# Column transforms in three chunks of 128 channels for two images, and smaller transfers around the convolution

## The chip, the core and the metric

The kernel runs on one core of a Trainium2 chip. The metric is device time in microseconds (us) of one execution. A core has TensorE (PE; its weight loads are listed apart as PEld), VectorE (DVE), ScalarE (ACT), GpSimd (POOL) and SyncE (SP, which issues all transfers here), each with its own instruction stream; they meet at semaphores.

## The reference, cut to what matters

The input is 16 images of 64 x 64 pixels with 96 channels. Three layers follow one another; the second holds one half of the change.

```python
def _L1_attn_ref(x, w1, ..., r, i, rb, ib, w2, ...):
    h = relu(bn1(x @ w1.T))                  # 96 -> 192 channels, 4096 tokens
    X = fft(h, axis=tokens, norm='ortho')
    rd, idg = diagonal(r), diagonal(i)
    xr = relu(X.real * rd - X.imag * idg + rb)
    xi = relu(X.imag * rd + X.real * idg + ib)
    y = ifft(xr + 1j * xi, axis=tokens, norm='ortho').real
    return bn2(y @ w2.T)                     # 192 -> 96 channels
```

Before it stands a convolution layer (group norm, resampling to a 96 x 96 grid, 96 to 384 channels, a polynomial, back to 96, resampling down, residual), and after it a quantised feed-forward layer.

## The kernel before, in words

Four functions run one after the other, with a barrier of all engines between them: `conv_layer`, `attention_rows`, `attention_columns` and `finish`. They hand their results over in device memory (`t1`, `rows`, `cols`). The 4096-point transform of a token line is split in row transforms of 64 points (`attention_rows` and `finish`) and column transforms of 64 points with the twiddles inside the matrices (`attention_columns`). A real input leaves 33 row bins.

**attention_columns.** The 16 images are 8 pairs; a step treats one group of 7 or 6 bins (`KB = [7, 7, 7, 6, 6]`) of one image, so a pair has 10 steps and the function 80. The 192 channels are two halves (u) of 96. Per step:

- `frequencies` (L1244): for each half and bin one float32 matmul, the image's rows as stationary operand of 96 columns, the bin's matrix `fwd` as moving operand of 128 columns, into `px`.
- ACT `spectrum` and `negative` and DVE `combine`, on 96 partitions: per half, ACT writes `a2` (L1305), `b` (L1307), `e` (L1308) and `neg` (L1317); DVE writes `top` (L1365), `minus` (L1368), `plus` (L1371) and the two parts of `f` (L1374, L1380). `px` of a half is free again after `plus`.
- `narrow` (L1256): per bin two matmuls, `f` stationary (96 rows x 128 columns), `w2` moving (96 columns), into `pw`; ACT copies `pw` to `g` (L1324).
- `columns` (L1268): per bin one matmul of the bin's matrix `back` with 96 columns of `g`, into `pq`; DVE copies `pq` to `q` (L1395) and SP stores it (L1205).

Each float32 matmul stands in the trace as two LDWEIGHTS and two MATMUL. PE's order in a step is frequencies of step t+1, narrow of t, columns of t-1. SP loads a whole image of a pair at once (L1197: two transfers of 1,536 KB), into one of two places of `a`; ahead of the first loads come eight transfers of weights (L1209).

**conv_layer.** Each image takes 24 grid steps on PE: `widen` (L461 to L466), `narrow` (L480), and, where their turn comes, `columns_up` (L449), `columns_down` (L493) and `rows_down` (L504); in the second image of a pair also `rows_up` (L439: 40 matmuls of 64 rows, 64 columns and 48 moving columns) of the next pair at every odd step from 1. SP's queue holds in this order, per image: the load of the next pair's x (L259, one transfer of 3 MB, in a pair's first image only), the last `send` (L292) and `load_z` (L301) of the image before, its `store` to `t1` (L282: two transfers of 768 KB, once all six parts of the residual sum at steps 6 to 11 are done), two sends, `load_res` (L273: two transfers of 768 KB, once the store has landed), then load_z and sends in turn. POOL reorders x by channel in 16 parts (L359, one a step from `REORDER_AT`), and DVE takes group statistics of a part (L667, one a step from `STATS_AT`).

An example of where weights' columns and partitions come from, in `frequencies`:

```python
last = nc.tensor.matmul(px[0:C, u, bank, col:col + 128], a[:, image, slot(at + j), C * u:C * (u + 1)],
                        fwd[:, at + j, :], start=True, stop=True)
```

## Time and profile before

| what | value |
|---|---|
| median of 3 runs | 3584.1 us (3566.78, 3584.86, 3584.1) |
| profiled execution | 3570.94 us, span 3569.1 us |
| mean granted TensorE clock | 0.971 |
| busy shares of the span | PE 91%, PEld 75%, DVE 67%, ACT 57%, POOL 34% |
| first matmul of the column stage | at 2463 us |
| last copy of the column stage | at 3052 us |

### The profile page before, as it was taken

How to read it: one execution, taken by the hardware profiler on the slowest of the kernel's cores; microseconds unless marked ns; L12 is line 12 of the kernel's file. 1: busy time of each engine (PE TensorE's matmuls, PEld its weight loads, DVE VectorE, ACT ScalarE, POOL GpSimd, SP SyncE). 2: the span in 40 equal slices, each digit the busy share in tenths (PEclk: the TensorE clock that was granted, in tenths of full speed). 3: DMA queues.
4: the chain of work that ended last, by engine and by line, in shares of the span. 5: the costliest groups of instructions: out<-in, count | busy, mean ns of one | idle time of the engine just before them, and what ended most of it. 6: DMA issues, size and time to landing. Idle time of an engine off the chain costs nothing. (4 is left out here: it accounts for less than half of the span.)

```text
span 3569.1 us, 104762 instructions
## 1 busy us (share of the span) xinstructions
PE 3258.7 (91%) x40024; PEld 2685.9 (75%) x40024; DVE 2375.7 (67%) x5670; ACT 2049.0 (57%) x3393; POOL 1220.4 (34%) x1274
## 2 busy tenths in 40 slices
PE   6999999999999999999999499996999999677776
PEld 5888888878888778788888377775999999433333
DVE  3645546546456455465455388985888888699998
ACT  3545545545555445455455155554677767588887
POOL 4424424324344244243333155550000000255555
PEclk9999999999999999999999699998999999999998
DMA  2434454354345334443454545545656654986652
GB/s 81 72 61 89 70 88 102 50 107 82 58 79 91 67 83 69 82 105 49 73 83 75 169 163 201 196 168 125 138 128 129 132 125 103 194 192 150 153 125 63
DMA packets 324802, 389.68 MB, mean 109 GB/s; under 512 B 184614, under 2 KB 292362, under 8 KB 318986
## 3 DMA queue, kind: packets, MB, share of 16 engines
q1 hardware_dynamic: 324362, 383.65, 48.9%
q8 instruction: 296, 4.85, 0.6%
q14 instruction: 144, 1.18, 0.1%
HBM read 220.01 MB, written 163.58 MB: 107 GB/s over the span
## 5 line engine op out<-in xcount | busy, mean ns | idle before, releaser
L611 ACT ACTIVATE c_lin<-c_ph,c_coef 128x384 f32<-128x384 f32 x1152 | 721.1, 671 | 647.4 <-PE c_ph L466 644.1
L710 DVE TENSOR_TENSOR c_s<-c_lin,c_ph 128x384 f32<-128x384 f32 x1152 | 638.8, 555 | 532.3 <-ACT c_lin L611 526.1
L480 PEld LDWEIGHTS c_pv<-c_w,c_s 128*64 128x64 f32 x13824 | 592.3, 138 | 97.4 <-issue 97.3
L480 PE MATMUL c_pv<-c_w,c_s 128*64 128x96 f32 x13824 | 664.7, 251 | 0.0
L377 POOL CAST c_x_hi<-c_xn 96x384 fp32r<-96x384 f32 x384 | 193.5, 504 | 1168.4 <-ACT c_xn L603 1167.1
L461 PE MATMUL c_ph<-c_x_hi,c_w_hi 97*128 97x384 f32 x1152 | 433.6, 376 | 10.5 <-issue 9.1
L603 ACT ACTIVATE c_xn<-c_px,c_shift,c_rstd 96x384 f32<-96x384 f32 x384 | 254.9, 664 | 283.4 <-PE c_px L449 282.3
L466 PE MATMUL c_ph<-c_x_lo,c_w_hi 97*128 97x384 f32 x1152 | 394.2, 342 | 6.6 <-issue 6.5
L379 POOL TENSOR_TENSOR c_x_lo<-c_xn,c_x_hi 96x384 fp32r<-96x384 f32 x384 | 386.6, 1007 | 30.8
L462 PE MATMUL c_ph<-c_x_hi,c_w_lo 97*128 97x384 f32 x1152 | 391.8, 340 | 0.0
L461 PEld LDWEIGHTS c_ph<-c_x_hi,c_w_hi 97*128 97x128 f32 x1152 | 219.5, 191 | 154.0 <-issue 129.2
L1244 PE MATMUL m_px<-fwd,m_a 128*96 128x128 f32 x2112 | 246.1, 274 | 29.8 <-DMA m_a<-rows 27.9
L1244 PEld LDWEIGHTS m_px<-fwd,m_a 128*96 128x96 f32 x2112 | 235.0, 164 | 30.8 <-issue 28.5
L730 DVE COPY c_u<-c_pe 128x384 f32<-128x384 f32 x192 | 107.1, 558 | 225.1 <-PE c_pe L493 216.3
L1256 PE MATMUL m_pw<-m_w,m_f 96*128 96x96 f32 x2112 | 247.0, 274 | 0.8 <-DVE m_f L1380 0.8
L1256 PEld LDWEIGHTS m_pw<-m_w,m_f 96*128 96x128 f32 x2112 | 242.1, 192 | 1.0 <-DVE m_f L1380 1.0
L493 PE MATMUL c_pe<-c_v,c_down_w 128*64 128x192 f32 x2304 | 229.6, 334 | 14.4 <-issue 13.3
L1579 POOL TENSOR_TENSOR f_tn<-f_tn,f_z 128x384 f32<-128x384 f32 x128 | 165.4, 1292 | 210.8 <-DVE f_z L1807 210.8
L462 PEld LDWEIGHTS c_ph<-c_x_hi,c_w_lo 97*128 97x128 f32 x1152 | 221.1, 192 | 0.0
L466 PEld LDWEIGHTS c_ph<-c_x_lo,c_w_hi 97*128 97x128 f32 x1152 | 220.4, 191 | 0.6 <-POOL c_x_lo L379 0.6
L1561 POOL MEMSET f_power<- 128x8 f32 x1 | 0.1, 110 | 632.3 <-POOLq L1135 632.3
L719 DVE TENSOR_TENSOR c_v<-c_pv,c_const_v 128x288 f32<-128x288 f32 x384 | 174.1, 453 | 51.0 <-PE c_pv L480 51.0
(131 smaller groups left out, 5819.9 us busy)
## 6 DMA issues: line engine op xcount, KB each, us to landing
rows<-r_seg SPq DMA_DIRECT2D x64, 768.0 KB, 3.2
m_a<-rows SPq DMA_DIRECT2D x32, 1536.0 KB, 18.3
zt<-c_u SPq DMA_DIRECT2D x384, 96.0 KB, 3.3
c_z<-zt SPq DMA_DIRECT2D x96, 384.0 KB, 6.2
c_xl<-in_x SPq DMA_DIRECT2D x8, 3072.0 KB, 10.5
c_res<-in_x SPq DMA_DIRECT2D x32, 768.0 KB, 8.1
t<-c_res SPq DMA_DIRECT2D x32, 768.0 KB, 7.8
r_t<-t SPq DMA_DIRECT2D x32, 768.0 KB, 7.9
```

The costliest lines, as they stand in the source:

```text
L377: nc.gpsimd.tensor_copy(x_hi[0:C, i % XS, :], xn[0:C, i % 2, :]).then_inc(hi_ready, 1)
L379: nc.gpsimd.tensor_tensor(x_lo[0:C, i % XS, :], xn[0:C, i % 2, :], x_hi[0:C, i % XS, :].bitcast(F32), ALU.subtract).then_inc(lo_ready, 1)
L461: nc.tensor.matmul(out, w1_hi[:, chunk], x_hi[:, i % XS, :], start=True, stop=False)
L462: nc.tensor.matmul(out, w1_lo[:, chunk], x_hi[:, i % XS, :], start=False, stop=False)
L466: nc.tensor.matmul(out, w1_hi[:, chunk], x_lo[:, i % XS, :], start=False, stop=True).then_inc(h_full, 1)
L480: last = nc.tensor.matmul(pv[SIDE * half:SIDE * (half + 1), i % 2, C * j:C * (j + 1)], s[:, i % 2, m, at:at + SIDE], w2[:, m, :], start=(m ...
L493: last = nc.tensor.matmul(pe_[SIDE * (r % 2):SIDE * (r % 2 + 1), to:to + 2 * C], down_w[:, n, :], v[:, at:at + 2, j, :], start=(j == GRID ...
L603: nc.scalar.activation(xn[0:C, i % 2, :], px[0:C, i % 2, 0:BN], ACT.Identity, bias=shift[:, par, b:b + 1], scale=rstd[:, par, b:b + 1]).th ...
L611: nc.scalar.activation(lin[:, m, :], ph[:, m, 0:BN], ACT.Identity, bias=coef[:, m, 1:2], scale=coef[:, m, 2:3]).then_inc(lin_ready, 1)
L710: nc.vector.tensor_tensor(s[:, i % 2, m, :], lin[:, m, :], ph[:, m, 0:BN], ALU.mult).then_inc(h_free, 1)
L1244: last = nc.tensor.matmul(px[0:C, u, bank, col:col + 128], a[:, image, slot(at + j), C * u:C * (u + 1)], fwd[:, at + j, :], start=True, st ...
L1256: last = nc.tensor.matmul(pw[:, j // 4, C * (j % 4):C * (j % 4 + 1)], f[:, t % 2, u, j, :, :], w2[:, u, :], start=(u == 0), stop=(u == U - 1))
```

## The change

In the column stage a step now treats both images of a pair. Their 2 x 192 = 384 channels lie side by side in `a` and are three chunks of 128 rows; chunk 1 holds the last 64 channels of the first image and the first 64 of the second. A group is the 7 or 6 bins of both images: 40 groups of 3 chunks. `frequencies` loads 128 columns of weights per chunk and bin; all of ACT's and DVE's elementwise work is on 128 partitions. `narrow` runs in two parts (s = 0, 1) over half of the group's bins; an image takes one matmul with all 128 rows (chunk 0 or 2) and one with 64 rows of chunk 1, the two images on alternate halves of the rows. `columns` has 192 moving columns, both images, in four parts (k = 0 to 3); DVE copies parts 0 and 1 out and ACT parts 2 and 3. ACT's and DVE's copies stand between the elementwise instructions of a chunk. SP loads one group for both images in four transfers, five groups ahead, and stores a group in two; the first group's load comes before the weights, which are now 23 transfers. Three loop passes hold two pairs each, where seven held one.

In the convolution x is loaded in 4 parts, residual input and store go in 3 parts of each half, the parts at other places of SP's queue, and POOL's reordering starts at step 7 for 6.

```diff
-    REORDER_AT, STATS_AT = 6, 8
+    REORDER_AT, STATS_AT = 7, 8
+    XPIECES, RPIECES = 4, 3
+    STORE_F = NR // RPIECES
...
+            def load_x(p, piece):
+                at = slice(ROW // XPIECES * piece, ROW // XPIECES * (piece + 1))
+                sp.dma_start(xl[:, at], x_pair[bass.ds(p, 1), :, at].rearrange("o p n -> (o p) n")).then_inc(x_loaded, 16)
...
+                    load_x(p + 1, 0)
                 if not first:
                     send(pp, pb_, ND - 1)
                     load_z(pp, pb_, ND // 2 - 1)
+                if b == 0 and more:
+                    for piece in range(1, XPIECES):
+                        sp.wait_ge(v_free, NB * n + piece + 1)
+                        sp.sem_inc(begun, 1)
+                        load_x(p + 1, piece)
+                if not first:
+                    for piece in range(RPIECES):
+                        store(pp, pb_, piece)
                 for x in range(2):
                     send(p, b, x)
...
-                load_res(p, b, first)
+                load_res(p, b, 0, first)
                 for k in range(1, ND // 2):
                     load_z(p, b, k - 1)
                     for x in range(2 * k, min(2 * k + 2, ND - 1)):
                         send(p, b, x)
+                    if k < RPIECES:
+                        load_res(p, b, k, first)
...
+    QUADS = {7: [2, 2, 2, 1], 6: [2, 2, 1, 1]}
+    NQ = 4
...
+    CHUNKS = 3
+    GROUPS_ = U * NB
+    STEPS = CHUNKS * GROUPS_
+    AHEAD = 2 * CHUNKS + 1
+    REST = CH - 128
...
+        spans = [(0, 0, 128, 0), (1, 0, REST, 128), (1, REST, 128, 0), (2, 0, 128, REST)]
+        PRE = [(gamma2[:, :], wide("L1_attn_bn2_gamma")), (shift2[:, :], wide("L1_attn_bn2_mean")),
+               (beta2[:, :], wide("L1_attn_bn2_beta"))]
+        for u, first, end, channel in spans:
+            PRE.append((w2[first:end, u, :], w["L1_attn_w2_t"][channel:channel + end - first, :]))
+            for tile, name in ((r, "L1_attn_r_diagonal"), (i_, "L1_attn_i_diagonal"), (rb, "L1_attn_rb"), (ib, "L1_attn_ib")):
+                PRE.append((tile[first:end, u:u + 1], column(name, channel, channel + end - first)))
...
+            def load(it, G):
+                rows = rows_in[bass.ds(U * it + G // NB, 1), :, :].rearrange("o r n -> (o r) n")
+                at, end = slot(AT[G % NB]), slot(AT[G % NB] + KB[G % NB])
+                for n in range(2):
+                    for half in range(2):
+                        first = SIDE * n + SLOTS * half
+                        sp.dma_start(a[SIDE * half:SIDE * (half + 1), at:end, CH * n:CH * (n + 1)],
+                                     rows[first + at:first + end, :].rearrange("r (w c) -> w r c", c=CH))\
+                            .then_inc(a_loaded[G % NB], 16)
...
+                sp.wait_ge(x_full, STEPS * it + CHUNKS * (G + 1))
+                sp.sem_inc(begun, 1)
+                load(it, G + NB)
...
+                sp.wait_ge(early_ready, 2 * GROUPS_ * it + 2 * G + 2)
+                sp.sem_inc(begun, 1)
+                sp.wait_ge(late_ready, 2 * GROUPS_ * it + 2 * G + 4)
...
+            load(0, 0)
             for tile, source in PRE:
+            for G in range(1, NB):
+                load(0, G)
+            for G in range(2):
+                load_next(0, G)
+            with sp.Fori(0, PAIRS // U - 1) as it:
+                for G in range(2, GROUPS_ + 2):
+                    load_next(it, G)
+                    store(it, G - 2)
...
...
+            def frequencies(it, c):
+                G, u = c // CHUNKS, c % CHUNKS
+                if u == 0:
+                    pe.wait_ge(a_loaded[G % NB], 64 * (U * it + G // NB) + 64)
+                pe.wait_ge(px_read, STEPS * it + c + 1)
+                pe.sem_inc(begun, 1)
+                for j in range(KB[G % NB]):
+                    (bank, col), at = where(j), AT[G % NB] + j
+                    last = nc.tensor.matmul(px[:, c % 2, bank, col:col + 128], a[:, slot(at), 128 * u:128 * (u + 1)],
+                                            fwd[:, at, :], start=True, stop=True)
+                last.then_inc(x_full, 1)
+            def narrow(it, G, s):
+                if s == 0:
+                    pe.wait_ge(f_ready, STEPS * it + CHUNKS * (G + 1) + 2)
+                pe.wait_ge(g_ready, 2 * (GROUPS_ * it + G) + s + 1)
+                pe.sem_inc(begun, 1)
+                spans = [(n, jj, at - AT[G % NB]) for jj, at in enumerate(half_bins(G, s)) for n in range(2)]
+                for x, (n, jj, j) in enumerate(spans):
+                    nc.tensor.matmul(pw[:, n, C * jj:C * (jj + 1)], f[:, G % 2, 2 * n, j, :, :], w2[:, 2 * n, :],
+                                     start=(x < 2), stop=False)
+                for x, (n, jj, j) in enumerate(spans):
+                    rows = slice(REST * n, REST * (n + 1))
+                    last = nc.tensor.matmul(pw[:, n, C * jj:C * (jj + 1)], f[rows, G % 2, 1, j, :, :], w2[rows, 1, :],
+                                            start=False, stop=(x >= len(spans) - 2))
...
+            def columns(it, G, k):
+                pe.wait_ge(g_ready, 2 * (GROUPS_ * it + G) + k // 2 + 2)
+                if k < 2:
+                    pe.wait_ge(late_ready, 2 * (GROUPS_ * it + G) + k + 1)
+                else:
+                    pe.wait_ge(early_ready, 2 * (GROUPS_ * it + G) + k - 1)
+                pe.sem_inc(begun, 1)
+                for position in bins(G, k):
+                    jj = position - half_bins(G, k // 2)[0]
+                    to = 2 * C * (slot(position) - slots_of(G, k)[0])
+                    last = nc.tensor.matmul(pq[:, k % 2, to:to + 2 * C], back[:, position, :], g[:, k // 2, jj, :, :],
+                                            start=(position != 1), stop=(position != 0))
...
+            def step(it, c, more, first):
+                G, u = c // CHUNKS, c % CHUNKS
+                if c + 1 < STEPS or more:
+                    frequencies(it, c + 1)
+                for k in range(2):
+                    if u == 0 and 0 <= G - 2 and (more or G - 2 < GROUPS_):
+                        columns(it, G - 2, k + 2)
+                if u > 0 and 0 <= G - 1 and (more or G - 1 < GROUPS_):
+                    narrow(it, G - 1, u - 1)
+                for k in range(2):
+                    if u == 2 and 0 <= G - 1 and (more or G - 1 < GROUPS_):
+                        columns(it, G - 1, k)
...
+                real, imag = halves(c)
+                nc.scalar.activation(a2[:, c % 2, 0:n, :], real, ACT.Identity, bias=rb2[:, u:u + 1], scale=r2[:, u:u + 1])
+                between(0)
+                nc.scalar.activation(b[:, c % 2, 0:n, :], imag, ACT.Abs, scale=i_[:, u:u + 1]).then_inc(b_ready, 1)
+                between(1)
+                nc.scalar.activation(e[:, c % 2, 0:n, :], real, ACT.Identity, bias=ib[:, u:u + 1], scale=i_[:, u:u + 1])\
+                    .then_inc(e_ready, 1)
+            def negative(it, c):
+                n = KB[c // CHUNKS % NB]
+                act.wait_ge(minus_ready, STEPS * it + c + 1)
+                act.wait_ge(f_ready, STEPS * it + c + 1)
...
+            def keep_narrow(it, G, s):
+                act.wait_ge(w_full, 2 * (GROUPS_ * it + G) + s + 5)
+                act.wait_ge(q_full, NQ * (GROUPS_ * it + G) + 2 * s + 2)
...
+            def keep_columns(it, G, k):
+                if k == 2:
+                    act.wait_ge(q_stored[G % NB], 32 * (U * it + G // NB) + 32)
+                act.wait_ge(q_full, NQ * (GROUPS_ * it + G) + k + NQ + 1)
...
+            def step(it, c, more, first):
+                G, u = c // CHUNKS, c % CHUNKS
+                def between(k):
+                    if u == 0 and k == 0 and 0 <= G - 2 and (more or G - 2 < GROUPS_):
+                        keep_narrow(it, G - 2, 1)
+                    if u == 1 and 0 <= G - 2 and (more or G - 2 < GROUPS_):
+                        keep_columns(it, G - 2, k + 2)
...
+            def combine(it, c, between):
...
+                dve.wait_ge(b_ready, count + 1)
...
+                dve.wait_ge(e_ready, count + 1)
...
+                between(0)
+                dve.wait_ge(f_ready, count + 1)
+                dve.sem_inc(begun, 1)
...
+                between(1)
+                if u == 0:
+                    dve.wait_ge(w_full, 2 * (GROUPS_ * it + G) + 2)
+                dve.wait_ge(top_ready, count + 2)
...
+            def imaginary(it, c):
...
+                dve.wait_ge(px_read, count + 3)
+                dve.wait_ge(neg_ready, count + 1)
+                dve.sem_inc(begun, 1)
...
+            def keep_columns(it, G, k):
+                if k == 0:
+                    dve.wait_ge(q_stored[G % NB], 32 * (U * it + G // NB) + 32)
+                dve.wait_ge(q_full, NQ * (GROUPS_ * it + G) + k + NQ + 1)
+                dve.sem_inc(begun, 1)
...
+            def step(it, c, more, first):
+                G, u = c // CHUNKS, c % CHUNKS
+                def between(k):
+                    if u == 0 and 0 <= G - 2 and (more or G - 2 < GROUPS_):
+                        keep_columns(it, G - 2, k)
+                if c < STEPS or more:
+                    combine(it, c, between)
+                else:
+                    between(0)
+                    between(1)
+                if c and (c - 1 < STEPS or more):
+                    imaginary(it, c - 1)
+            everywhere(dve, step)
```

## Rows read from the trace of the kernel before

**Rows 1.** Windows: busy us of each engine, clock, DMA share, GB/s; ten column steps.

```profile
2545.81:2618.21 72.40, 72.40 (x659) 72.40 (x659) 62.94 (x124) 50.82 (x101) 0.00 (x0) 1.00 0.60 129
```

**Rows 2.** Timeline, column stage, one step on PEld and the next one's start.

```profile
2702.63 2.65 PEld L1244 LDWEIGHTS m_px<-fwd,m_a 128*96 128x96 f32 x24
...
2705.23 3.21 PEld L1256 LDWEIGHTS m_pw<-m_w,m_f 96*128 96x128 f32 x28
...
2708.36 1.64 PEld L1268 LDWEIGHTS m_pq<-m_g,back 128*128 128x128 f32 x14
...
2709.92 2.65 PEld L1244 LDWEIGHTS m_px<-fwd,m_a 128*96 128x96 f32 x24
```

**Rows 3.** Timeline of PEld elsewhere: convolution, then the row stage (with its PE row).

```profile
767.23 1.52 PEld L480 LDWEIGHTS c_pv<-c_w,c_s 128*64 128x64 f32 x36 [0.25 <-issue]
...
768.87 0.76 PEld L449 LDWEIGHTS c_px<-c_up,c_y1a 64*96 64x96 f32 x16
...
2426.80 1.28 PEld L992 LDWEIGHTS r_ph<-r_w,r_tt 97*128 97x128 f32 x8
2426.90 1.47 PE L992 MATMUL r_ph<-r_w,r_tt 97*128 97x192 f32 x8
```

**Rows 4.** Lines by shape, column stage: busy us, mean ns, idle before.

```profile
L1308 ACT ACTIVATE m_e<-m_px,m_ib,m_i 96x448 f32<-96x448 f32 x96 | 69.3, 722 | 0.0
...
L1368 DVE SCALAR_TENSOR_TENSOR m_minus<-m_px,m_r,m_e 96x448 f32<-96x448 f32 x96 | 65.0, 677 | 0.0
...
L1307 ACT ACTIVATE m_b<-m_px,m_i 96x448 f32<-96x448 f32 x96 | 60.0, 625 | 0.0
...
L1324 ACT ACTIVATE m_g<-m_pw 128x384 f32<-128x384 f32 x80 | 37.6, 470 | 3.8 <-PE m_pw L1256 3.8
...
L1395 DVE COPY m_q<-m_pq 128x384 f32<-128x384 f32 x64 | 35.1, 549 | 5.2 <-PE m_pq L1268 5.2
```

**Rows 5.** Waits of PE in the convolution (60 to 1975 us): total, times, longest.

```profile
PE c_pe L493 <- issue: 13.3, 4, 3.6
...
PE c_px L439 <- issue: 9.0, 6, 2.0
PE c_ph L466 <- issue: 6.5, 3, 2.4
```

**Rows 6.** Timeline, convolution: SP's store and residual load, and a gap of PE.

```profile
704.21 1.14 SPq L282 DMA_DIRECT2D t<-c_res  x2
...
718.41 1.22 SPq L273 DMA_DIRECT2D c_res<-in_x  x2
...
730.60 0.91 PE L493 MATMUL c_pe<-c_v,c_down_w 128*64 128x192 f32 x4 [3.56 <-issue]
```

**Rows 7.** DMA queues in 718.5 to 727 us: packets, MB, share of 16 engines.

```profile
q1 hardware_dynamic: 307, 1.70, 90.9%
```

**Rows 8.** DMA queues in 727 to 729 us.

```profile
q8 instruction: 1, 0.02, 4.3%
```

**Rows 9.** Windows of 50 us, convolution: first and last of seven with those waits.

```profile
200.00:250.00 50.00, 47.12 (x818) 38.10 (x815) 22.66 (x42) 23.42 (x41) 12.07 (x16) 0.98 0.44 85
...
1700.00:1750.00 50.00, 46.71 (x735) 39.87 (x733) 20.95 (x42) 23.40 (x42) 12.09 (x16) 0.93 0.63 97
```

**Rows 10.** Timeline, start of the column stage: weights, image loads, folding, first matmul.

```profile
2439.77 0.36 SPq L1209 DMA_DIRECT2D m_w<-in_L_attn_w  x1
...
2443.56 19.12 SPq L1197 DMA_DIRECT2D m_a<-rows  x4
...
2446.64 0.16 DVE L1357 TENSOR_SCALAR m_rb<-m_rb 96x2 f32<-96x2 f32 x1
...
2463.01 5.20 PE L1244 MATMUL m_px<-fwd,m_a 128*96 128x128 f32 x28 [27.95 <-DMA m_a<-rows]
```

**Rows 11.** Timeline, end of the convolution: last store, first transfer of the row stage.

```profile
2007.14 1.11 SPq L282 DMA_DIRECT2D t<-c_res  x2
...
2016.55 0.36 SPq L927 DMA_DIRECT2D r_t<-t  x1
```

More of the change, by code:

```diff
@@ L329, in _ @@
             load_z(PAIRS - 1, 1, ND // 2 - 1)
-            store(PAIRS - 1, 1)
-            sp.wait_ge(t1_stored, 32 * IMAGES)
+            for piece in range(RPIECES):
+                store(PAIRS - 1, 1, piece)
+            sp.wait_ge(t1_stored, 32 * RPIECES * IMAGES)
         @block.gpsimd
@@ L1166, in attention_columns @@
         folded = sem("folded")
-        a_loaded = [sem(f"a_loaded{n}") for n in range(2)]
-        a_read = sem("a_read")
+        begun = sem("begun")
+        a_loaded = [sem(f"a_loaded{n}") for n in range(NB)]
         x_full = sem("x_full")
@@ new lines, in _ @@
+            for G in range(2):
[4 more added lines that the diff above has]
+                    store(it, G - 2)
+            for G in range(2, GROUPS_ + 2):
+                if G < NB:
+                    load_next(PAIRS // U - 1, G)
+                store(PAIRS // U - 1, G - 2)
+            for n in range(NB):
+                sp.wait_ge(q_stored[n], 32 * (PAIRS + 1))
@@ L1223, in _, with everywhere @@
         @block.gpsimd
         def _(pool):
-            pool.sem_inc(a_read, 2)
-            for n in range(2):
-                pool.sem_inc(q_stored[n], 16 * NB)
+            for n in range(NB):
+                pool.sem_inc(q_stored[n], 32)
+        def everywhere(engine, step):
+            for c in range(AHEAD):
+                step(0, c, True, True)
+            with engine.Fori(0, PAIRS // U - 1) as it:
+                for c in range(AHEAD, AHEAD + STEPS):
+                    step(it, c, True, False)
+            for c in range(AHEAD, AHEAD + STEPS):
+                step(PAIRS // U - 1, c, False, False)
@@ L1233, in _ @@
             pe.wait_ge(folded, 2)
-            def frequencies(p, t):
-                image, at, n = (t // NB) % 2, AT[t % NB], KB[t % NB]
-                if t % NB == 0:
-                    pe.wait_ge(a_loaded[image], 32 * (p + t // STEPS) + 32)
-                for u in range(U):
-                    pe.wait_ge(px_read, U * STEPS * p + U * t + u + 1)
-                    for j in range(n):
-                        bank, col = where(j)
-                        last = nc.tensor.matmul(px[0:C, u, bank, col:col + 128], a[:, image, slot(at + j), C * u:C * (u + 1)],
-                                                fwd[:, at + j, :], start=True, stop=True)
-                    last.then_inc(x_full, 1)
@@ L1248, in narrow @@
-            def narrow(p, t):
-                n = KB[t % NB]
-                pe.wait_ge(f_ready, U * STEPS * p + U * (t + 2))
-                pe.wait_ge(g_ready, STEPS * p + t + 1)
-                for j in range(n):
-                    for u in range(U):
-                        last = nc.tensor.matmul(pw[:, j // 4, C * (j % 4):C * (j % 4 + 1)], f[:, t % 2, u, j, :, :],
-                                                w2[:, u, :], start=(u == 0), stop=(u == U - 1))
-                last.then_inc(w_full, 1)
@@ L1260, in columns @@
-            def columns(p, t):
-                at, n = AT[t % NB], KB[t % NB]
-                pe.wait_ge(g_ready, STEPS * p + t + 2)
-                pe.wait_ge(q_ready, STEPS * p + t + 1)
-                for j in range(n):
-                    to, position = slot(at + j) - slot(at), at + j
-                    last = nc.tensor.matmul(pq[:, to // 4, C * (to % 4):C * (to % 4 + 1)], back[:, position, :],
-                                            g[:, t % 2, j, :], start=(position != 1), stop=(position != 0))
-                last.then_inc(q_full, 1)
@@ L1272, in iteration @@
-            def iteration(p, more):
-                for t in range(1, STEPS + more):
-                    if t + 1 < STEPS or more:
-                        frequencies(p, t + 1)
-                    narrow(p, t)
-                    columns(p, t - 1)
-            for t in range(2):
-                frequencies(0, t)
-            narrow(0, 0)
-            with pe.Fori(0, PAIRS - 1) as p:
-                iteration(p, True)
-            iteration(PAIRS - 1, False)
-            columns(PAIRS - 1, STEPS - 1)
+            def frequencies(it, c):
[9 more added lines that the diff above has]
+                last.then_inc(x_full, 1)
@@ L1288, in _ @@
+            frequencies(0, 0)
+            everywhere(pe, step)
         @block.scalar
```

290 lines of the change are left out of this document (123 added, 167 removed).

## The prediction

> **What bounds the kernel now.** Two stretches matter, and for each I read the windows first (is PE ever idle?), then the timeline of one period (what does PE do in it?), then the waits.
>
> In the column stage the windows answer at once: ten steps take 72.40 us, in which PE and its weight loads are both busy for 72.40, at clock 1.00; DVE works for 62.94 and ACT for 50.82 [rows 1]. The stage's steady part is 8 such windows, 579 us. PE is the bound, and the timeline gives the price of each of its instructions, as the distance from one group's first load to the next group's: 24 of `frequencies` in 2.60 us, so 0.108 each; 28 of `narrow` in 3.13, 0.112; 14 of `columns` in 1.56, 0.111 [rows 2]. As a test: 264, 264 and 132 of them in ten steps make 72.7 us against 72.40. Note that 96 moving columns cost no less than 128: with 128 columns of weights the loads set the pace.
>
> In the convolution PE is busy nearly always too, but in the second image of each pair it stops inside a block of matmuls, where no semaphore stands: 4, 6 and 3 waits called "issue", 28.8 us in all [rows 5]. The timeline puts them behind SP's two large bursts: store at 704.21, residual load at 718.41, PE standing until 730.60 [rows 6]. In the 8.5 us of that load the DMA queue q1 moved 1.70 MB and the 16 engines were taken for 90.9% [rows 7], and no packet of the instruction queue appears; one lands in the 2 us behind it [rows 8]. So PE seems to have run out of instructions while their packet stood behind the burst. After these stops the clock is lower: the seven windows of 50 us that hold or follow them lie below 1.00, by 0.02 to 0.10, 0.41 together [rows 9], and since a stretch at the lower level does half its work, that is 0.41 x 50 = 20.5 us. Up to 49 us are to be had here.
>
> **The column stage after, on PE.** A group of 7 bins for both images replaces two steps.
>
> - `frequencies`: 3 chunks x 7 bins x 2 instructions = 42 where there were 56. Weights are now 128 columns and moving ones 128; neither row has both. 0.108 (moving 128) is the lower end, 0.117 (1.64/14 with the last load's end) the upper [rows 2]; I take 0.112: 4.70 us.
> - `narrow`, 128 rows: 28 at 0.112 = 3.14.
> - `narrow`, 64 rows: 28 more, the images on alternate halves of the rows. The nearest row is L449, also 64 rows on alternate halves with alternate banks: 16 loads of 96 columns in 0.76, 0.048 each, against 0.108 to 0.112 for whole rows, so two run side by side. Ends: 0.048, and 0.112 if nothing overlaps. I take 0.060 for 128 columns: 1.68. Going from one kind of tile to another costs 0.12 (the 36 of L480 end at 768.75, L449 starts at 768.87) [rows 3]; four such changes per group, 0.48.
> - `columns`: 14 with 192 moving columns. L992 moves 192 at 128 columns of weights: 8 in 1.28 us on the loads, 1.47 on the matmuls [rows 3]; 0.160 to 0.184, I take 0.160, the steady pace: 2.24.
>
> Sum 12.24 us. For 6 bins the same terms are 36, 24, 24, 12 instructions: 4.03 + 2.69 + 1.44 + 0.48 + 1.92 = 10.56. Three groups in five have 7 bins, so 11.57 on average; two steps were 14.48 [rows 1].
>
> The changes of tile deserve a second look. The Trainium skill, TensorEngine Tiling (Array Packing), section Tiling Modes, has it that changing the tiling mode drains TensorE. The bracket of L480, which follows whole-array matmuls, shows 0.25 us [rows 3]; at that price the four changes would be 1.0 us, and the total 21 us higher.
>
> **The stall that the order brings.** All copies now stand between elementwise instructions, on both engines. After `narrow` part 1, PE has parts 0 and 1 of `columns` (8 x 0.16 = 1.28) and the next chunk's `frequencies` (14 x 0.112 = 1.57): 2.85 us. Then it wants part 2, which needs the bank of part 0 copied out. That copy comes after ACT's copy of `narrow` (576 elements, about 0.63 by 0.470 for 384), `b` 0.625, `e` 0.722, DVE's `minus` 0.677, and is itself 0.549 [rows 4]: 3.20 us. Stall about 0.4. Part 3 waits for the next copy: `plus` (as `minus`, 0.677) and 0.549 make 1.23, beside 0.64 of part 2: about 0.5. So 0.9 per group, 12.45 with it, and 40 groups make 498 us against 579: **81 us less**. Ends: without a stall 0.9 x 40 = 36 us more, 117 in all; and nothing, the gain eaten by longer stalls (below).
>
> What lies beside PE fits: elementwise work falls to three quarters of the instructions (120 chunks for 160), so DVE is at most 62.94 x 0.75 = 47 us per pair, ACT 50.82 x 0.75 + about 4 for its share of the copies = 42, against 62 of PE [rows 1]. `px` of a chunk is free after `a2` (as `e`), `b`, `e`, `minus` and `plus`, 3.4 us [rows 4], and wanted again a chunk later, some 4 us. SP's loads are five groups, some 60 us, ahead. The semaphore counts called `begun` I cost at nothing.
>
> **Start of the stage.** Eight weight transfers take 3.79 us of SP's time, 0.47 each; PE waits until 2463.01 for a whole image [rows 10]. After: the first group's four loads are 6/32 of the present ones, which take 19.12 for four, so 3.6 us; then 23 x 0.47 = 10.8; then 3.2 us from the last issue to the end of folding (2446.80) and 0.3 for its extra instructions. 2457.7: **5 us less**; ends 8 less, 6 more.
>
> **The convolution.** Bursts of 1.5 MB become three of 0.5 MB, ten us apart since they follow the residual parts and sends. A packet that waits behind one of them waits about 3 us for 8; the longest stop is 3.6 [rows 5], so nearly all should go. I take 80% of 49: **39 us less**; ends 49 less, and 5 more if SP's longer queue (8 more transfers per image, some 4 us of 120) delays sends. x in four parts waits for the image's first steps and is complete by step 5, before POOL's step 7; statistics now follow POOL by one step. At the end the last store is a third: of the 9.4 us between it and the next stage [rows 11] **4 less**; ends 7 and 0. At the start three more transfers on SP ahead of the weights: 1.4 **more**.
>
> Sum: -81 -5 -39 -4 +1 = -128 from the profiled execution's 3571: 3443. That execution lies 13 us below the median and 8 below the mean of the three runs; I add 7: **3450**.
>
> **Rivals.**
>
> - The 64-row matmuls don't overlap: 0.112 for 0.060, without the 0.48 for changes: 0.9 us a group more, 36 in all: 3486. Against it L449's row.
> - The elementwise chain sets the pace: three chunks now pass in a row through ACT and DVE with copies between, and a stall of 2.9 for 0.9 us per group eats the loop's gain: 3531. For it: both engines' copies sit on the path; against: their sums leave a quarter free.
> - Smaller transfers change nothing, as PE's stops come from `rows_up`, 160 instructions in a burst, and not from the DMA queue: 3489. The Trainium skill, DMA: Bandwidth & Descriptors, section Queues, rings and completion order, says that each DMA engine takes turns between its queues packet by packet; by that rule an instruction packet would never stand behind a whole burst, and this rival would hold. Against it stand the empty 8.5 us and the packet right after them [rows 7, 8].
> - Slower: the same starving moves into the column stage, where SP now issues four loads and two stores in every group. A stop like 3.56 us [rows 6], with half as much again for the clock, is 5.3 us in each of 40 groups: 3450 + 212 = 3662. It decides from 128/40 = 3.2 us per group. Against it: loads of 1,536 KB run there today, DMA at 0.60, and PE does not stop once [rows 1].
>
> **Numbers.** Forecast 0.60, no overlap 0.13, chain 0.08, nothing in the convolution 0.14, slower 0.05. The range: down to 3400 (no stall, all 49 us), up to 3520, which takes in the first and third rival and half of the second. A measurement of this kernel tells 0.5%, 18 us, from no change. Faster 0.92: all but the last rival and the case in which the second and third come together (3570), 0.03; slower 0.05.
>
> **What will show it.** In the column stage a pair in about 62 us, PE's loads of 64 rows at 0.06, two short gaps of PE before `columns` parts 2 and 3, waiting for DVE's copy; first matmul near 2457 less what the convolution saved; in the convolution no "issue" waits in L493, L439 and L466, and those windows at clock 1.00. The forecast is wrong if PE shows gaps above 2 us per group, or if the convolution's stops stay although its bursts are short.

## The result, and the profile after

The changed kernel takes 3456.2 us (median of 4 runs, 3453.0 to 3457.3), the kernel before 3576.8 in the same session: a ratio of 0.9663, with a 95% interval of 0.963 to 0.9695. The forecast was 3450. The profiled execution has a span of 3451.2 us against 3569.1, and the two traces, read at the first instruction of each stage, say where the 117.9 us between them lie (between the last `columns_down` and the last `rows_down` stand another 25.1 us, the same in both):

| stretch | before | after | difference | forecast |
|---|---|---|---|---|
| convolution, to the last `columns_down` | 1979.3 | 1935.7 | -43.5 | -39 +1 |
| its tail: last `rows_down` to the row stage | 12.2 | 7.1 | -5.1 | -4 |
| row stage | 423.2 | 423.1 | -0.1 | 0 |
| column stage, its start to the first matmul | 23.2 | 18.9 | -4.4 | -5 |
| column stage, first matmul to the last stage | 592.7 | 532.9 | -59.8 | -81 |
| last stage | 513.4 | 508.4 | -5.0 | 0 |

The loop of the column stage gave a quarter less than the sum had it; the convolution a little more. The 5 us of the last stage, which the change doesn't touch, are put down to nothing: in the other profiled runs whose last stage was the same it took 508.1 to 518.9 us.

First the windows of the column stage after: one pair of images (five groups) in the middle of the loop, and one group. The columns are those of [rows 1].

```profile
2598.61:2661.95 63.34, 60.81 (x530) 56.67 (x529) 47.03 (x86) 43.35 (x81) 0.00 (x0) 1.00 0.64 151
2661.95:2674.32 12.37, 11.81 (x105) 11.01 (x103) 9.25 (x18) 8.76 (x18) 0.00 (x0) 1.00 0.61 151
```

A pair takes 63.34 us for 72.40, at the same clock of 1.00. But where PE was busy for all of the window before, it now stands for 2.5 of 63.3 by its own rows, whose ends are modelled. DVE at 47.03 is what the forecast had. The timeline of that one group, PE's weight loads alone, answers [rows 2]; its `narrow` and `columns` belong to a group of 6 bins, its `frequencies` to one of 7:

```profile
2661.95 1.87 PEld L1329 LDWEIGHTS m_pw<-m_w,m_f 128*128 128x128 f32 x16
2663.91 0.97 PEld L1333 LDWEIGHTS m_pw<-m_w,m_f 64*128 64x128 f32 x16
2664.98 1.64 PEld L1315 LDWEIGHTS m_px<-fwd,m_a 128*128 128x128 f32 x14
2666.54 0.97 PEld L1329 LDWEIGHTS m_pw<-m_w,m_f 128*128 128x128 f32 x8
2667.60 0.52 PEld L1333 LDWEIGHTS m_pw<-m_w,m_f 64*128 64x128 f32 x8
2668.22 1.27 PEld L1349 LDWEIGHTS m_pq<-m_g,back 128*128 128x128 f32 x8
2669.47 1.69 PEld L1315 LDWEIGHTS m_px<-fwd,m_a 128*128 128x128 f32 x14
2671.38 0.30 PEld L1349 LDWEIGHTS m_pq<-m_g,back 128*128 128x128 f32 x2 [0.22 <-issue]
2672.44 0.30 PEld L1349 LDWEIGHTS m_pq<-m_g,back 128*128 128x128 f32 x2 [0.76 <-issue]
2672.71 1.69 PEld L1315 LDWEIGHTS m_px<-fwd,m_a 128*128 128x128 f32 x14
2674.32 1.87 PEld L1329 LDWEIGHTS m_pw<-m_w,m_f 128*128 128x128 f32 x16
```

Read from start to start, each kind has its price. `frequencies` (L1315): 14 in 1.56, so 0.111 each. `narrow` on 128 rows (L1329): 16 in 1.96 and 8 in 1.06, so 0.1125 each and 0.16 left over. On 64 rows (L1333): 16 in 1.07 and 8 in 0.62, so 0.056 each and 0.17 left over. The two remainders are the changes of tile, four per group, 0.66 us. `columns` (L1349): 8 in 1.25, 0.156 each. And ahead of `columns` parts 2 and 3 the two short gaps, 0.22 + 0.76 = 0.98 here.

What no step of the forecast had is at the end of a pass of the loop. The lines around a jump back, on the same view:

```profile
2698.30 0.30 PEld L1349 LDWEIGHTS m_pq<-m_g,back 128*128 128x128 f32 x2 [0.56 <-issue]
2702.28 3.06 PEld L1315 LDWEIGHTS m_px<-fwd,m_a 128*128 128x128 f32 x14 [3.68 <-issue]
2705.22 3.26 PEld L1329 LDWEIGHTS m_pw<-m_w,m_f 128*128 128x128 f32 x16
...
2708.57 0.97 PEld L1333 LDWEIGHTS m_pw<-m_w,m_f 64*128 64x128 f32 x16
```

PE stands for 3.68 us, and what follows runs at half the pace: the 14 loads take 3.06 for 1.64. It happens twice, at 2565 and 2699 us, where the loop of three passes turns; behind the first the granted clock is 0.50 from 2569 to 2574.5. Counted from a pair's first `frequencies` load to the next pair's, the two pairs with a stop take 70.48 and 69.96 us where the one between them takes 63.34: 7.1 and 6.6 us more, 13.8 in all.

The start of the stage answers [rows 10]: four transfers of the first group, 23 small ones (0.43 to 0.61 us each), folding, first matmul.

```profile
2391.06 2.73 SPq L1241 DMA_DIRECT2D m_a<-rows  x4
...
2409.93 5.58 PE L1315 MATMUL m_px<-fwd,m_a 128*128 128x128 f32 x28 [23.58 <-DVE m_rb L1466]
```

The first matmul now waits for the folded weights, no longer for an image. In the convolution the waits of PE, 60 to 1950 us, answer [rows 5] (L481, L486 and L513 are L461, L466 and L493 of before):

```profile
PE c_ph L481 <- issue: 9.3, 2, 4.7
PE c_pe L513 <- issue: 4.5, 3, 1.7
...
PE c_ph L486 <- issue: 0.4, 1, 0.4
```

Of 28.8 us in thirteen stops inside blocks of matmuls 4.9 in four are left. The two of L481 were there before too (9.1 us); they stand where the convolution's loop turns. Of the windows of 50 us that answer [rows 9] one is left at 0.97 and, behind the two turns of the loop, two at 0.93 as before; the others are at 1.00. By the prediction's own sum that is (0.41 - 0.03) x 50 = 19 us of clock, beside 23.9 of stops; together they make up the 43.5. At the end of the convolution (answers [rows 11]) the last `rows_down`, whose store is now a third, is 7.1 us ahead of the row stage:

```profile
1960.89 1.98 PE L524 MATMUL c_pe<-c_z,c_down_h 96*64 96x512 f32 x4 [0.79 <-DVE c_res L758]
...
1967.99 0.36 SPq L947 DMA_DIRECT2D r_t<-t  x1
```

### The profile page after: what moved, and what is told of

Its sections match the earlier page's. It is cut to its first block and busy times, and to the rows that moved or that the text cites. A ratio compares the mean times of both kernels' runs of the same rounds, so it can differ in the third digit from the quotient of the medians.

```text
span 3451.2 us, 103793 instructions
## 1 busy us (share of the span) xinstructions
PE 3148.9 (91%) x38968; PEld 2548.1 (74%) x38968; DVE 2245.4 (65%) x5367; ACT 1983.1 (57%) x3233; POOL 1221.2 (35%) x1274
## 5 line engine op out<-in xcount | busy, mean ns | idle before, releaser
L481 PE MATMUL c_ph<-c_x_hi,c_w_hi 97*128 97x384 f32 x1152 | 429.9, 373 | 10.8 <-issue 9.3
L486 PE MATMUL c_ph<-c_x_lo,c_w_hi 97*128 97x384 f32 x1152 | 391.2, 340 | 0.5 <-issue 0.4
L481 PEld LDWEIGHTS c_ph<-c_x_hi,c_w_hi 97*128 97x128 f32 x1152 | 217.3, 189 | 146.7 <-issue 121.8
L1315 PE MATMUL m_px<-fwd,m_a 128*128 128x128 f32 x1584 | 206.0, 282 | 34.4 <-DVE m_rb L1466 23.6
L513 PE MATMUL c_pe<-c_v,c_down_w 128*64 128x192 f32 x2304 | 226.7, 331 | 5.6 <-issue 4.5
L1315 PEld LDWEIGHTS m_px<-fwd,m_a 128*128 128x128 f32 x1584 | 194.5, 196 | 40.2 <-issue 36.2
L486 PEld LDWEIGHTS c_ph<-c_x_lo,c_w_hi 97*128 97x128 f32 x1152 | 217.9, 189 | 0.6 <-POOL c_x_lo L399 0.6
L739 DVE TENSOR_TENSOR c_v<-c_pv,c_const_v 128x288 f32<-128x288 f32 x384 | 173.8, 453 | 43.5 <-PE c_pv L500 43.5
L1022 PE MATMUL r_pf<-r_h,r_row_fwd 128*128 128x384 f32 x512 | 189.9, 493 | 1.2 <-DVE r_seg L1109 1.2
L1833 ACT ACTIVATE f_y<-f_pm 128x1536 f16<-128x1536 f32 x128 | 184.5, 1442 | 10.5 <-PE f_pm L1768 10.4
```

The source lines that it names most:

```text
L481: nc.tensor.matmul(out, w1_hi[:, chunk], x_hi[:, i % XS, :], start=True, stop=False)
L486: nc.tensor.matmul(out, w1_hi[:, chunk], x_lo[:, i % XS, :], start=False, stop=True).then_inc(h_full, 1)
L513: last = nc.tensor.matmul(pe_[SIDE * (r % 2):SIDE * (r % 2 + 1), to:to + 2 * C], down_w[:, n, :], v[:, at:at + 2, j, :], start=(j == GRID ...
L1022: last = nc.tensor.matmul(pf[:, j, 0:2 * CH], row_fwd[:, :], h[:, i % 2, at:at + 2 * CH], start=True, stop=True)
L1315: last = nc.tensor.matmul(px[:, c % 2, bank, col:col + 128], a[:, slot(at), 128 * u:128 * (u + 1)], fwd[:, at, :], start=True, stop=True)
```

## The experiments

All ratios are to the kernel before in the same session, with 95% intervals; its median lay between 3571 and 3577 us in all of them.

### Each half alone

Run 1 puts the column stage of before into the changed kernel, run 2 the convolution of before.

```diff
 # run 1
-def attention_columns(...):   # changed
+def attention_columns(...):   # as before
 # run 2
-def conv_layer(...):          # changed
+def conv_layer(...):          # as before
```

> The changed convolution with the column stage of before. Theory (the two parts add): the convolution's last rows 43.5 us earlier and its tail 5 us shorter, so about 49 us less than before: 3528, ratio 0.986. Rival (the convolution's gain is given back further on, since the stages share the queue that fetches instructions): less than 30 us.

> The convolution of before with the changed column stage. Theory: the two traces give the column stage 64 us less (first matmul 4.5 earlier after the stage's start, loop 60 shorter), so about 3513, ratio 0.982; the stops of PE in the convolution (28.8 us) are back. Rival: the column stage gains what the prediction said, 86 us, and something else in the changed kernel costs 20: 3491, ratio 0.976.

Measured: run 1 3529.5 us, ratio 0.9859 (0.9824 to 0.9895); run 2 3509.9, 0.9826 (0.9786 to 0.9866). Taken from before's 3572.2 that is 43 and 62 us, 105 together, against some 120 for both; the intervals reach 12 and 14 us to either side and leave room for that. In run 2 the column stage is 550.3 us long, in the changed kernel 551.8: the 60 and not the 81 belong to the stage itself.

### What the two gaps wait for

Run 3 moves `columns` parts 2 and 3 one chunk later on PE, and ACT's copies of them with it.

```diff
                 for k in range(2):
-                    if u == 0 and 0 <= G - 2 and (more or G - 2 < GROUPS_):
+                    if u == 1 and 0 <= G - 2 and (more or G - 2 < GROUPS_):
                         columns(it, G - 2, k + 2)
...
-                    if u == 1 and 0 <= G - 2 and (more or G - 2 < GROUPS_):
+                    if u == 2 and 0 <= G - 2 and (more or G - 2 < GROUPS_):
                         keep_columns(it, G - 2, k + 2)
```

> The changed kernel with PE's columns parts 2 and 3 moved one chunk later (behind the frequencies of the next chunk but one, ahead of narrow part 1), and ACT's copies of them one chunk later too. Theory (PE's 1.04 us of gaps per group ahead of parts 2 and 3 are the wait for DVE's copies, 40 groups): the gaps go, a pair of images takes 58.1 us for 63.3, and 42 us go: 3414. Rival (the elementwise chain sets the pace, the gap only shows where it lands): the gap moves to PE's wait for plus ahead of frequencies, and less than 12 us go: 3444 or more.

Measured: 3453.7 us, 0.9653 (0.9619 to 0.9687): no gain. The waits of its column stage (engine, waiter, releaser, total, times, longest) and one such place in its timeline:

```profile
PE m_px L1315 <- DVE m_plus L1483: 37.0, 40, 1.9
...
PE m_pq L1349 <- issue: 0.6, 1, 0.6
```

```profile
2658.38 0.55 DVE L1521 COPY m_q<-m_pq 128x384 f32<-128x384 f32 x1
...
2658.84 0.61 DVE L1483 SCALAR_TENSOR_TENSOR m_plus<-m_px,m_r,m_e 128x384 f32<-128x384 f32 x1
2659.37 0.55 DVE L1521 COPY m_q<-m_pq 128x384 f32<-128x384 f32 x1
2659.60 1.57 PE L1315 MATMUL m_px<-fwd,m_a 128*128 128x128 f32 x12 [0.84 <-DVE m_plus L1483]
```

The gap ahead of L1349 is gone, and one of 0.9 us stands ahead of `frequencies` instead, 40 times (three of them at the stage's start): they wait for `plus`, and `plus` stands behind DVE's first copy. So the rival's sign came true, but not its reason: DVE has 9.3 us of work in a group of 12.4. That leaves the order, the copies standing ahead of what PE waits for, which run 10 puts to the test.

### What the jump back costs

Run 4 is the changed kernel with the loop of the column stage written out, on every engine.

> The changed kernel with the column stage's loop of three passes written out, no loop left in that stage. Theory (the two gaps of PE of 4.0 and 3.7 us at 2565 and 2699 us are the jumps back, where instructions must be fetched anew; with the lower clock behind each they cost 13.4 us): both go, 13 us less: 3443. Rival (the gaps come from another wait at that place, or straight code is fetched no faster): the gaps stay or others come, within 4 us of 3456.

```diff
-            with engine.Fori(0, PAIRS // U - 1) as it:
+            for it in range(PAIRS // U - 1):
```

Measured: 3440.0 us, 0.9618 (0.9588 to 0.9649). Both stops are gone: of PE's waits ahead of L1315 the two long ones, 3.8 and 3.4 us in the changed kernel, have no successor, and none there is over 1.8 but the first of the stage. The stage is 16.1 us shorter; besides the stops, every pair takes 62.99 us for 63.34.

Then why did before not stop, in a loop that turns six times? Run 11 gives the kernel before a longer pass, on every engine (PE is shown), and changes nothing else:

```diff
-            with pe.Fori(0, PAIRS - 1) as p:
-                iteration(p, True)
+            with pe.Fori(0, 3) as p2:
+                for h in range(2):
+                    iteration(2 * p2 + h, True)
+            iteration(PAIRS - 2, True)
```

> The kernel before, its column loop turned into three passes of two pairs each (and one pair written out behind them) where seven passes of one pair stood; nothing else. Theory (a jump back is free as long as the pass is short, 1,320 loads and matmuls on PE in the kernel before, and stops PE when it is long, 2,112 in the changed kernel; here 2,640): two stops of some 4 us with the lower clock behind them, 13 us more than before: 3584, ratio 1.004. Rival (the stop comes from the new order of the work, not from the length of a pass): no stop, within 4 us of before.

Measured: 3593.4 us, 1.0046 (1.0025 to 1.0066), 21 us more (9 to 24 by the interval). PE's weight loads at the first of two places:

```profile
2636.41 5.43 PEld L1250 LDWEIGHTS m_px<-fwd,m_a 128*96 128x96 f32 x28 [8.12 <-issue]
2641.79 3.21 PEld L1262 LDWEIGHTS m_pw<-m_w,m_f 96*128 96x128 f32 x28
```

The stop belongs to the length of a pass, and is even longer here (8.1 us). Lined up by the loads and matmuls of one pass on PE: 1,024 in the row stage and 1,320 in the column stage of before, no stop; 1,728 in the last stage (stops of 4.0 and 4.2 us), 2,112 in the column stage after (3.8 and 3.4) and 2,640 in run 11 (8.0 and 7.9).

Here it is, first for the old column loop (2547.5 to 2984.3 us, six turns; q1 is the only queue at work), then for two passes of the changed one (2564.6 to 2831.8) and two of run 11 (2626.4 to 2939.1):

```profile
q1 hardware_dynamic: 58145, 56.61, 61.1%
```

```profile
q8 instruction: 20, 0.33, 0.5%
```

```profile
q8 instruction: 24, 0.39, 0.6%
```

In the old loop not one packet of instructions comes in 437 us, so its code must be there already. The row stage's loop needs none on q8 either; the changed column loop, run 11's and the last stage's (20 packets in two passes) are brought again in every pass. Straight code is brought too, 34 packets in run 4's stage, and PE doesn't stop for it: the stop belongs to the jump back to code that isn't there any more. In each of the four stops of the changed kernel and run 11 a packet of q8 starts before PE goes on (at 2565.7 and 2699.5, and at 2633.4 and 2789.5). What sets the length of a stop, 3.4 to 8 us, stays open.

### Both acted on

Run 10 has run 4's straight code, run 3's order on PE, and in addition the copies behind `plus` on DVE and behind `e` on ACT.

```diff
 # ACT, spectrum
-                between(0)
                 nc.scalar.activation(b[...
-                between(1)
                 nc.scalar.activation(e[...
+                between()          # g of narrow; parts 2 and 3 of columns
 # DVE, combine
-                between(0)
                 dve.wait_ge(f_ready, count + 1)
...
                 nc.vector.scalar_tensor_tensor(plus[...
+                between(0)
                 between(1)
```

> The changed kernel with the column stage's loop written out, columns parts 2 and 3 one chunk later on PE, and the copies out of the elementwise chain: DVE's two behind plus, ACT's four behind e. Theory (the gap of 1.04 us per group is a chain of copies ahead of what PE waits for; with only PE's order moved it turned up as a wait for plus, which stands behind DVE's first copy): the gap goes in all 40 groups, 42 us less than the run with the loop alone written out: 3398, ratio 0.951. Rival (ACT and DVE cannot go faster than this whatever the order): 3430 or more.

Measured: 3402.9 us, 0.9514 (0.9475 to 0.9553), 37 less than run 4. The window of one pair, from its first `frequencies` load to the next pair's, and all of PE's waits in that column stage:

```profile
2518.80:2577.14 58.34, 58.34 (x530) 56.46 (x528) 47.32 (x87) 42.55 (x80) 0.00 (x0) 1.00 0.69 163
```

```profile
PE m_px L1315 <- DVE m_plus L1482: 3.9, 3, 1.8
PE m_pw L1329 <- ACT m_g L1411: 2.2, 2, 1.1
PE m_px L1315 <- issue: 0.4, 1, 0.4
```

PE is busy for 58.34 of 58.34 us again. Against run 4's 62.99 the gaps were worth 4.65 us a pair, 0.93 a group and 37 in eight pairs; 35 arrive in the length of the stage (500.5 us for 535.7).

Run 12 writes out the loops of all four stages in run 10's kernel, by the same edit.

> As the run with the copies moved, and the loops of all four stages written out. Theory (every long loop stops PE at its jump back: in the changed kernel two stops of 4.7 us in the convolution with some 3 us of clock each, and two in the last stage that cost its windows 4 and 6 us of DVE's time): 25 us less than that run, 3373, ratio 0.944. Rival (code that is longer in all has to be fetched too, and the stops only move): no difference.

Measured: 3380.9 us, 0.9455 (0.9415 to 0.9494), 22 less than run 10 and 75 less than the changed kernel. The row stage starts 12.0 us earlier, the last stage is 9.2 shorter (502.9 for 512.1; with its loop it took 508.1 us or more in every trace, so at least 5 of them are clear). In the convolution these are PE's waits called "issue" now, 60 to 1935 us:

```profile
PE c_px L459 <- issue: 2.0, 1, 2.0
...
PE c_pe L513 <- issue: 1.1, 1, 1.1
```

The waits at the loop's first matmul are gone, and straight code brought no new ones to speak of.

### Which transfers stopped PE in the convolution

Run 6 makes residual and store whole again (`RPIECES = 1`), run 7 x (`XPIECES = 1`).

> The changed kernel with residual input and store whole again (two transfers of 768 KB each), only x in four parts. Theory: all thirteen stops are back (28.8 us, of which 24 had gone) and the lower clock behind them, and the tail of the convolution: 3456 + 40 + 5 = 3501, ratio 0.979. Rival (x in four parts took away a share of the stops): clearly less than that, 3480 or below.

> The changed kernel with x whole again (one transfer of 3 MB per pair), residual input and store in parts. Theory (before, no stop of PE stood behind x's load, as the first image of a pair spends its instructions more slowly): within 4 us of 3456, ratio 0.966. Rival (x's burst would starve PE as the others did, and its four parts are worth a third of the gain): 3468 or more, with stops of PE some 10 to 20 us behind x's load.

Measured: run 6 3495.9 us, 0.979 (0.9777 to 0.9804); run 7 3460.8, 0.9694 (0.9673 to 0.9715). All of the gain that is clear of the noise belongs to residual and store: run 7 is 5 us above the changed kernel by the medians, and it has fewer stops. Run 6 has the thirteen stops back, 26.8 us of 28.8 (L481 is the loop's turn):

```profile
PE c_pe L513 <- issue: 12.8, 4, 3.6
PE c_ph L481 <- issue: 9.5, 2, 4.9
PE c_px L459 <- issue: 8.2, 6, 2.1
PE c_ph L486 <- issue: 5.8, 3, 2.2
```

Smaller parts came with three other things: gaps between the bursts, more transfers, and rows cut from 12 KB to 4 KB each. Run 5 keeps the residual's three parts per half but sends all six at once, run 9 sends the same 1.5 MB at once in eight transfers of 16 whole rows.

```diff
 # run 5
-                load_res(p, b, 0, first)
+                for piece in range(RPIECES):
+                    load_res(p, b, piece, first)
...
 # run 9, in load_res
+                    for at in range(0, SIDE, 16):
+                        sp.dma_start(res[SIDE * half + at:SIDE * half + at + 16, :],
+                                     x_pair[bass.ds(p, 1), SIDE * b + at:SIDE * b + at + 16, RW * C * half:RW * C * (half + 1)]...
```

> The changed kernel with the residual input still in three parts, but all six transfers one behind the other where the one burst stood before; store and x stay as changed. Theory (a packet of instructions waits for what stands ahead of it in the DMA engines, so the length of the burst counts, not that of a transfer): PE's stops some 12 us behind the residual load (L493 and L466 before, 19.8 us in seven waits) come back, about 15 us of idle time and 8 of clock, 3479, ratio 0.973. Rival (shorter transfers alone let the instruction packets in between): no more stops than in the changed kernel (4.9 us), 3456, ratio 0.966.

> As the run with the residual input's six transfers in one burst, but cut otherwise: eight transfers of 16 rows, each row 12 KB in one piece as before (there 4 KB). Theory (the length of the single packet decides, 12 KB for 4 KB; the burst has the same 1.5 MB in both): PE's stops some 12 us behind the residual load come back (19.8 us in seven waits before), with the clock behind them some 25 us: 3483, ratio 0.975. Rival (the size of a transfer decides, 192 KB here): no such stops, as with 4 KB, 3460, ratio 0.969.

Measured: run 5 3461.2 us, 0.9695 (0.9681 to 0.9709); run 9 3516.4, 0.9823 (0.9784 to 0.9862). PE's waits, run 5 and then run 9:

```profile
PE c_ph L480 <- issue: 9.6, 2, 5.0
PE c_px L458 <- issue: 4.7, 4, 1.5
...
PE c_pv L499 <- issue: 0.6, 1, 0.6
```

```profile
PE c_pe L515 <- issue: 19.2, 7, 4.1
PE c_ph L488 <- issue: 12.4, 6, 2.7
PE c_ph L483 <- issue: 8.9, 2, 4.6
PE c_pv L502 <- issue: 6.7, 9, 1.4
PE c_px L461 <- issue: 4.8, 4, 1.7
```

Apart from the turn of the loop (L480, L483) run 5 has 5.3 us of stops, run 9 43.1. Same bytes, same place in the queue, and run 9 has the shorter transfers. Of run 9's 43.1 us 31.6 begin within 15 us of a residual load's last transfer, of run 5's none. All DMA packets in the first 8.5 us of such a load of run 9 (603.2 to 611.7), then in 6.4 us of one of run 5 (587.6 to 594):

```profile
DMA packets 301, 1.29 MB, mean 152 GB/s; under 512 B 111, under 2 KB 208, under 8 KB 208
```

```profile
DMA packets 484, 1.37 MB, mean 214 GB/s; under 512 B 98, under 2 KB 183, under 8 KB 483
```

With rows of 12 KB 93 packets of 301 are over 8 KB, each a whole row; with 4 KB only one is, an instruction packet of q14, not of PE's q8. On q8 the pause over this load is 19.6 us in run 9 (601.38 to 620.96, and PE stops) and 15.1 in run 5 (585.58 to 600.64, and PE doesn't), 15.6 in before (594.76 to 610.34, nor does it there).

Runs 5, 6 and 9 differ in the number of transfers per image too (six, two, eight) and in the rows of one (64, 64, 16). But six stand between two and eight, and run 6 stops with 64 rows as run 9 does with 16: of the three, those with rows of 12 KB stop PE. Two things limit this. Run 9's load lasts 11 us (604.2 to 615.1), run 5's 7 (588.9 to 595.9) and that of before 7 (719.7 to 726.5), so that it stops PE for longer than before did is not due to the row alone. And long rows don't always stop PE: x in run 7 comes in rows of 24 KB, in the first image of a pair, and PE doesn't stop behind it. For the store no run separates rows from burst.

### Whether alternation makes the 64-row matmuls overlap

Run 8 takes the matmuls of 64 rows image by image (and moves their `stop` flags accordingly).

```diff
+                spans = sorted(spans)
                 for x, (n, jj, j) in enumerate(spans):
                     rows = slice(REST * n, REST * (n + 1))
```

> The changed kernel with narrow's matmuls of 64 rows in another order: all of the first image (rows 0 to 63), then all of the second (rows 64 to 127), where they alternate. Theory (the alternation lets two run side by side, 0.056 us each for 0.112): 26.4 per group on average and 40 groups, 0.056 x 1056 = 59 us more if none overlaps, 3515, ratio 0.983. Rival (the pitch comes from 64 rows alone, not from the alternation): no change, 3456.

Measured: 3493.2 us, 0.9779 (0.9765 to 0.9793), 37 more than the changed kernel; its column stage is 29.1 longer (580.8 for 551.8), the rest lies outside it. In its trace 16 loads of 64 rows and then 8, with what follows each:

```profile
2681.57 1.49 PEld L1334 LDWEIGHTS m_pw<-m_w,m_f 64*128 64x128 f32 x16
2683.16 1.64 PEld L1315 LDWEIGHTS m_px<-fwd,m_a 128*128 128x128 f32 x14
...
2685.78 0.53 PEld L1334 LDWEIGHTS m_pw<-m_w,m_f 64*128 64x128 f32 x8
2686.41 1.27 PEld L1350 LDWEIGHTS m_pq<-m_g,back 128*128 128x128 f32 x8
```

16 take 1.59 us for 1.07, but 8 (four per image) take 0.63, as with alternation; 12, elsewhere, 1.14 for 0.84. So the order makes the overlap, though short runs still overlap in part or whole: 40 x 0.52 and 24 x 0.30 make 28 us, which is why the stage grew by 29 and not by 59.

## Why the prediction was right, and which steps missed

**PE's prices in the column stage held.** The sum without stalls was 11.57 us a group, 57.85 a pair; run 10, which shows PE without gaps, has 58.34. Of its terms `frequencies` (0.112 forecast, 0.111 measured), whole-row `narrow` (0.112, 0.1125) and `columns` (0.160, 0.156) fit, 64 rows were a little cheaper (0.060, 0.056) and the four changes of tile dearer (0.48, 0.66).

**The stall was sized nearly right, 0.9 us forecast and 0.93 measured, and named too narrowly.** The 0.93 is run 4's pair less run 10's, 62.99 less 58.34, over five groups. The step took parts 2 and 3 of `columns` for the place that waits. Run 3 shows that `plus` stands in the same chain and would have held PE by 0.9 anyway.

**The mis-sized term is the column loop, -81 forecast and -59.8 measured.** 8.7 us of the difference are in the pair (8 x 63.34 = 506.7 for 498; the changes of tile alone are 0.18 a group, 7). The two jumps back are 13.8, and no term held them; 1.1 come back where the stage fills and drains. On the jumps the prediction saw that PE in the old loop "does not stop once" and never asked what the turn of a pass costs that is longer. Run 11 shows that the old loop was free because its pass was short.

The Trainium skill, Runtime: NRT & Kernel Launch, section Instruction fetch mechanics, states that PE's instruction memory takes 2,048 instructions, in blocks of 256, and that a taken branch whose target isn't in the current window of two pages waits for a fetch. The traces agree on the wait: q8 brings nothing to passes that turn freely, and brings code anew to those that stop. They put its beginning elsewhere: 1,320 loads and matmuls are more than two blocks of 256 and turned freely, while the last stage stops with 1,728, or 1,934 with all of PE's entries in the trace, which is less than 2,048. In this kernel the limit lies between 1,320 and 1,728 loads and matmuls, and what sets it is not shown.

**Start of the stage and tail of the convolution** came out at 4.4 and 5.1 us for 5 and 4.

**The convolution gave 43.5 for 39, by a step that was wrong, so its size came out partly by luck.** The forecast had a packet of instructions stand behind the whole burst, so that a third of the burst would cost a third of the stop. Run 5 has the whole burst and hardly a stop, run 9 has it in 12 KB rows and more stops than before: for the residual load what counts is the length of the row, and the change had cut it from 12 to 4 KB along with the burst. Rival three drew the other false conclusion: the stops went though `rows_up` stayed as it was. The rule named with it (the Trainium skill, DMA: Bandwidth & Descriptors, section Queues, rings and completion order: turns are taken packet by packet) agrees with run 5, where a whole burst hardly delays PE; that smaller transfers then change nothing doesn't follow when their packets are shorter. How a long row holds PE up is not settled: a packet of 12 KB took 0.94 us in the load of [rows 7] and 1.6 in run 9 (medians), and the stops are up to 4. Nor is it settled why run 9 stops PE also in the first image of a pair (3.83 us at 623.71), where before did not.

**The other rivals.** Without overlap 36 us would have been lost: run 8 makes it happen in part, at 29 in the column stage. The elementwise chain does set the pace in places, but by its order, for 0.93 us a group and not 2.9. Starving moved into the column stage as the last rival feared, though not in every group and not through SP's transfers: at the loop's turn alone, 14 us, far from the 128 from which it would have decided.

That the total came within 6 us of 3450 is in part luck as well: by the traces the column loop missed by 21, and the convolution with its start (5.5), its tail (1) and a last stage that the change doesn't touch (5) made up for half of it.

## What to carry to other kernels

When a loop's body grows, count the instructions that one pass puts on each engine and look for "issue" gaps at the turn: here the jump was free up to 1,320 loads and matmuls on PE and cost some 5 to 11 us a turn from 1,728 on. Writing the loops out was worth 16 us in the column stage and 22 in the other three, taking the copies out of the chain 37. A gap that waits for a copy is moved, not removed, when the waiter alone is put later; take the copy out of the chain as well. And where a large load stops an engine with a dense instruction stream, try shorter rows first: here they did it without spreading the load in time.

## What the runs showed of the hardware that was not expected

- A loop's turn stopped PE for 3.4 to 4.2 us at passes of 1,728 and 2,112 loads and matmuls, 8 us at 2,640 in run 11, and not at all at 1,024 and 1,320; behind the stops in the column stages PE ran at half pace for some 5 to 6 us, at a granted clock of 0.50. A loop that turned freely drew no instruction packet on PE's queue at all (none in 437 us); one that stopped drew its code again in every pass (20 packets in two passes of 2,112).
- A residual load of 1.5 MB in rows of 12 KB cost 43 us of stops over sixteen images (run 9), the same bytes in pieces of 4 KB 5 us (run 5).
- Matmuls on two halves of the rows overlapped also without strict alternation, as long as no more than four loads stood together per half (0.63 us for 8 either way); with six 12 took 1.14 us for 0.84, with eight 16 took 1.59 for 1.07.
